# Scores of four head groups in one piece, both shifts behind one another, and the input normalised on GpSimd

**Trace summary.** How to read it: one execution, slowest core, us unless ns; L and a number is a source line. 1 busy time by engine, 2 the same in 40 slices (tenths; PEclk the granted TensorE clock), 3 DMA queues, 4 the chain that set the end, 5 groups by cost and what they waited for, 6 DMA issues and landing times. The chain is left out here.

```text
span 862.5 us, 21438 instructions
## 1 busy us (share of the span) xinstructions
PE 770.1 (89%) x6551; PEld 580.4 (67%) x6551; DVE 585.5 (68%) x1759; ACT 503.3 (58%) x1364; POOL 416.6 (48%) x736
## 2 busy tenths in 40 slices
PE   8999996898889999999978877999979888789990
PEld 3666664898557788788756653666658556569990
DVE  8899994344457888888755557999947637833433
ACT  3677773676256776776644633777754334346662
POOL 5457766000644466675353338666226713735451
PEclk9999996999999999999999986999999789979996
DMA  9999861442100000110004621000000223122215
GB/s 315 389 404 403 268 259 33 91 92 62 26 14 9 14 24 17 27 27 11 18 20 105 150 66 32 20 20 20 2 1 2 78 76 96 54 64 71 74 49 159
DMA packets 69999, 78.97 MB, mean 92 GB/s; under 512 B 13185, under 2 KB 59409, under 8 KB 69633
## 3 DMA queue, kind: packets, MB, share of 16 engines
q1 hardware_dynamic: 57392, 61.17, 22.6%
q0 software_dynamic: 6368, 13.38, 5.4%
q10 hardware_dynamic: 6128, 3.06, 1.3%
HBM read 31.61 MB, written 45.96 MB: 90 GB/s over the span
## 5 line engine op out<-in xcount | busy, mean ns | idle before, releaser
L341 POOL DMA_INDIRECT routed_region<-routed_lines,line_slots x96 | 95.9, 999 | 37.3 <-issue 24.8
L1499 PE MATMUL banks<-exps,work 128*128 128x128 f32 x718 | 105.5, 283 | 8.4 <-ACT exps L1559 6.5
L1499 PEld LDWEIGHTS banks<-exps,work 128*128 128x128 f32 x718 | 91.3, 194 | 13.8 <-ACT exps L1559 11.9
L864 ACT ACTIVATE probs_keymajor<-banks 128x512 f32<-128x512 f32 x128 | 69.6, 595 | 35.2 <-PE banks L639 35.2
L735 DVE TENSOR_REDUCE small<-banks 128x8 f32<-128x1024 f32 x64 | 77.4, 1209 | 3.2 <-PE banks L610 1.9
L279 POOL TENSOR_TENSOR small<-small,half_and_eps 128x1 f32<-128x1 f32 x128 | 73.9, 577 | 10.1
L603 PE MATMUL banks<-work 32*128 32x512 f32 x256 | 75.0, 663 | 3.2 <-DVE exps L744 3.2
L744 DVE TENSOR_TENSOR exps<-banks,small 128x1024 f32<-128x1024 f32 x64 | 77.6, 1213 | 0.3
L373 POOL DMA_INDIRECT late_results<-routed_region,line_slots x64 | 63.9, 998 | 24.7 <-issue 23.7
L639 PE MATMUL banks<-consts,exps 128*128 128x128 f32 x512 | 69.8, 280 | 1.5 <-ACT work L895 1.1
L639 PEld LDWEIGHTS banks<-consts,exps 128*128 128x128 f32 x512 | 56.9, 145 | 19.4 <-issue 13.0
(11 more groups left out here) (278 smaller groups left out, 1835.5 us busy)
## 6 DMA issues: line engine op xcount, KB each, us to landing
routed_region<-mid SPq DMA_DIRECT2D x52, 528.0 KB, 7.2
exps<-routed_region SPq DMA_DIRECT2D x125, 66.0 KB, 2.0
weights_f<-in_weights_f SPq DMA_DIRECT2D x1, 4096.0 KB, 17.2
routed_region<-work SPq DMA_DIRECT2D x63, 64.0 KB, 1.9
weights_f<-in_weights_f SPq DMA_DIRECT2D x3, 1024.0 KB, 12.5
shifted_rows<-work SPq DMA_DIRECT2D x16, 128.0 KB, 1.8
work<-expert_results SPq DMA_DIRECT2D x8, 256.0 KB, 5.3
routed_region<-routed_lines,line_slots POOLq DMA_INDIRECT x96, 2.4
```

The source lines that it names most:

```text
L341: nc.gpsimd.indirect_dma_start(k.regions[layer % 2], bass.IndirectOffsetOnAxis(k.slots[:, b, j:j + 1], 0), k.line[:, b % LINES, j, :], Non ...
L864: nc.scalar.activation(k.pT[:, g * 512:(g + 1) * 512], bank[:, PT + g % 2, :], ACT.Copy).then_inc(s.pT, 1)
L1499: last = nc.tensor.matmul(bank[:, 2 + m % 4, i * T:(i + 1) * T], tile.weights[:, m % COPIES, i * 128:(i + 1) * 128], tile.gotT[:, m % 2, : ...
```

**Starting point.**

| | us |
|---|---|
| median of 3 runs | 862.66 (860.1 to 863.28) |
| the profiled execution | 864.32 |
| its span | 862.5 |
| TensorE busy | 770.1 (89%) |
| VectorE busy | 585.5 (68%) |
| ScalarE busy | 503.3 (58%) |
| GpSimd busy | 416.6 (48%) |

**Reference program.**

```python
# B = 16 batches, T = 128 tokens, D = 128, 16 heads of DH = 8
q = layernorm(x)                      # layer 0: q itself; layer 2: q @ W_q.T + b_q
k, v = ctx, ctx                       # layer 2: ctx @ W_k.T + b_k, ctx @ W_v.T + b_v
scores = einsum('bhqd,bhkd->bhqk', qh, kh) / sqrt(8)
scores = where(dist > 64, -inf, scores)          # layer 0 only
y = einsum('bhqk,bhkd->bhqd', softmax(scores), vh)
x = x + tanh(g) * (y @ W_out.T + b_out)
```

**Modification.** TensorE issues the scores of all four head groups in one stage, once both shifts of the batch before are done. VectorE's list is reordered so that both halves of one batch are handled in one step, with the division between the second maximum and the second shift. The normalisation of the attention's input moves from VectorE to GpSimd. The product with the values is written to bank 5 instead of bank 4. All four lists have new orders and lags.

```diff
@@ -278,9 +278,9 @@
         wait(pool, sem.var_eps, n)
         nc.gpsimd.tensor_tensor(rstd[:, s, 1:2], rstd[:, s, 0:1], k.half[:, 0:1], ALU.pow).then_inc(sem.rstd, 1)
 
-    def normalise(dve, dst, src, s, n):
-        wait(dve, sem.rstd, n)
-        return nc.vector.tensor_scalar(dst, src, mv[:, s, 0:1], rstd[:, s, 1:2], ALU.subtract, ALU.mult)
+    def normalise(engine, dst, src, s, n, unit=nc.vector):
+        wait(engine, sem.rstd, n)
+        return unit.tensor_scalar(dst, src, mv[:, s, 0:1], rstd[:, s, 1:2], ALU.subtract, ALU.mult)
 
     return statistics, deviation, normalise
 
@@ -525,6 +525,7 @@
     c, cols = k.c, k.cols
     bank = k.bank
     MA, MB, PT = 6, 7, 4
+    PV = 1
     w = k.work
     qT = split(w[:, 0:256], T)
     kx = w[:, 1024:2048].rearrange("p (s j t) -> p s j t", s=2, j=HG)
@@ -591,28 +592,24 @@
 
         @block.tensor
         def _(pe):
-            def scores(first):
-                def stage(b, sl):
-                    wait(pe, s.q, b + 1)
-                    wait(pe, s.keys, b + 1)
-                    wait(pe, s.shifted, b * 2 + (first // 2 - 1))
-                    if masked and b == 0 and first == 0:
-                        pe.wait_ge(s.masked, 2)
-                    for g in range(first, first + 2):
-                        rows_ = slice(32 * g, 32 * g + 32)
-                        last = nc.tensor.matmul(bank[:, g, :], qT[rows_, sl, :],
-                                                kx[rows_, sl, :, :].rearrange("p j t -> p (j t)"),
-                                                start=True, stop=not masked)
-                    if masked:
-                        for g in range(first, first + 2):
-                            for near, far in ((0, WINDOW), (WINDOW, 0)):
-                                rows_ = slice(near, near + WINDOW)
-                                last = nc.tensor.matmul(split(bank[rows_, g, :], T)[:, :, far:far + WINDOW],
-                                                        k.maskb[rows_, near:near + WINDOW],
-                                                        split(k.maskb[rows_, 128:], T)[:, :, far:far + WINDOW],
-                                                        start=False, stop=True)
-                    last.then_inc(s.scores, 1)
-                return stage
+            def all_scores(b, sl):
+                wait(pe, s.q, b + 1)
+                wait(pe, s.keys, b + 1)
+                wait(pe, s.shifted, b * 2)
+                if masked and b == 0:
+                    pe.wait_ge(s.masked, 2)
+                last = [nc.tensor.matmul(bank[:, g, :], qT[32 * g:32 * g + 32, sl, :],
+                                         kx[32 * g:32 * g + 32, sl, :, :].rearrange("p j t -> p (j t)"),
+                                         start=True, stop=not masked) for g in range(NG)][1::2]
+                for half in range(2):
+                    for g in (2 * half, 2 * half + 1) if masked else ():
+                        for near, far in ((0, WINDOW), (WINDOW, 0)):
+                            rows_ = slice(near, near + WINDOW)
+                            last[half] = nc.tensor.matmul(split(bank[rows_, g, :], T)[:, :, far:far + WINDOW],
+                                                          k.maskb[rows_, near:near + WINDOW],
+                                                          split(k.maskb[rows_, 128:], T)[:, :, far:far + WINDOW],
+                                                          start=False, stop=True)
+                    last[half].then_inc(s.scores, 1)
 
             def output_transpose(b, sl):
                 wait(pe, s.ots, b + 1)
@@ -630,7 +627,7 @@
                     wait(pe, s.exp, b + 1)
                     for g in range(first, first + 2):
                         wait(pe, s.pT, b * NG + (g - 1))
-                        if g == 0:
+                        if g == PV:
                             wait(pe, s.ots, b)
                         if not project and b == 0 and g == 0:
                             pe.wait_ge(s.ctxT, 4)
@@ -672,7 +669,7 @@
                 for g in range(NG):
                     for j in range(HG):
                         h = g * HG + j
-                        last = nc.tensor.matmul(bank[32 * j:32 * j + 32, PT, g * T:(g + 1) * T], vpad[:, sl, h, :],
+                        last = nc.tensor.matmul(bank[32 * j:32 * j + 32, PT + PV, g * T:(g + 1) * T], vpad[:, sl, h, :],
                                                 k.pT[:, h * T:(h + 1) * T], start=True, stop=True)
                 last.then_inc(s.pv, 1)
 
@@ -709,11 +706,11 @@
                 pe.wait_ge(ld.ident, 16)
                 first_load.turn_context(pe, 0)
                 first_load.keep_busy(pe, 1)
-            walk(pe, [(out_T, 5), (scores(0), 2), (qkv, 1), (out, 5), (pv, 4), (scores(2), 2),
-                  (probs(0), 3), (output_transpose, 4), (probs(2), 3), (in_T, 0)]
+            walk(pe, [(all_scores, 1), (in_T, 0), (pv, 3), (qkv, 0), (probs(0), 2), (output_transpose, 3), (probs(2), 2),
+                  (out_T, 3), (out, 3)]
                  if project else
-                 [(pv, 3), (in_T, 0), (busy, 0), (next_T, 5), (scores(2), 1), (busy, 1), (ranks, 6), (logits, 5), (probs(0), 2),
-                  (output_transpose, 3), (probs(2), 2), (out_T, 3), (scores(0), 0), (out, 3), (context, 0)])
+                 [(next_T, 5), (in_T, 0), (busy, 0), (pv, 3), (ranks, 6), (logits, 5), (probs(0), 2), (output_transpose, 3),
+                  (probs(2), 2), (out_T, 3), (out, 3), (all_scores, 0), (context, 0), (busy, 0), (busy, 0)])
             if not project:
                 then.tensor(pe)
 
@@ -769,10 +766,6 @@
                 if not project and b == 0:
                     first_load.mask(dve)
 
-            def norm_in(b, sl):
-                wait(dve, s.xTp, b - 1)
-                norm1(dve, xh[:, sl, :], at(k.x, b), sl, b + 1).then_inc(s.xh, 1)
-
             def stats_out(b, sl):
                 wait(dve, s.added, b + 1)
                 stats2(dve, at(k.x, b), sl, b + 1, s.xh2)
@@ -789,11 +782,10 @@
             def placed(b, sl):
                 place(dve, b, bank[:, MA, 256:256 + n_gate])
 
-            walk(dve, [(shift(1), 4), (norm_in, 1), (stats_in, 0), (maximum(0), 3), (add, 6), (shift(0), 3),
-                  (maximum(1), 3), (divide, 5)]
+            walk(dve, [(maximum(0), 3), (shift(0), 3), (maximum(1), 3), (divide, 5), (shift(1), 3), (add, 5), (stats_in, 0)]
                  if project else
-                 [(shift(1), 5), (stats_in, 0), (chosen, 9), (norm_out, 8), (add, 7), (maximum(0), 4),
-                  (stats_out, 7), (shift(0), 4), (placed, 9), (maximum(1), 4), (divide, 6), (norm_in, 1)])
+                 [(maximum(0), 4), (stats_out, 7), (shift(0), 4), (maximum(1), 4), (divide, 6), (shift(1), 4), (stats_in, 1),
+                  (chosen, 8), (norm_out, 7), (placed, 9), (add, 6)])
             if not project:
                 then.vector(dve)
 
@@ -828,6 +820,10 @@
                 wait_apart(pool, k, s.pv, b - 1)
                 nc.gpsimd.tensor_copy(vpad[:, sl, :, 0:DH], split(at(vtok, b), DH)).then_inc(s.vpad, 1)
 
+            def norm_in(b, sl):
+                wait(pool, s.xTp, b - 1)
+                norm1(pool, xh[:, sl, :], at(k.x, b), sl, b + 1, nc.gpsimd).then_inc(s.xh, 1)
+
             def counted(b, sl):
                 if b < B - 1:
                     count(pool, b)
@@ -843,10 +839,10 @@
             if not project:
                 first_load.gpsimd(pool)
                 begin(pool)
-            walk(pool, [(fetched, -1), (dev_in, 0), (spread_values, 3), (spread_keys, 1), (bias, 4)]
+            walk(pool, [(fetched, -1), (spread_keys, 1), (dev_in, 0), (norm_in, 0), (spread_values, 3), (bias, 3)]
                  if project else
-                 [(dev_in, 0), (dev_out, 6), (bias, 4), (sent, 8), (spread_values, 2), (counted, 7),
-                  (spread_keys, 1), (ranking, 5)])
+                 [(spread_keys, 1), (dev_in, 0), (norm_in, 0), (dev_out, 5), (bias, 3), (spread_values, 2), (counted, 7),
+                  (ranking, 5), (sent, 8)])
             if not project:
                 then.gpsimd(pool)
 
@@ -892,7 +888,7 @@
             def outputs(b, sl):
                 wait(act, s.pv, b + 1)
                 wait(act, s.otr, b)
-                nc.scalar.activation(ots, bank[:, PT, :], ACT.Copy).then_inc(s.ots, 1)
+                nc.scalar.activation(ots, bank[:, PT + PV, :], ACT.Copy).then_inc(s.ots, 1)
 
             def logits(b, sl):
                 wait_apart(act, k, s.logits, b + 1)
@@ -910,9 +906,9 @@
             else:
                 first_load.scalar(act)
                 first_load.copy_context(act, 0)
-            walk(act, [(queries, 1), (outputs, 4), (probs_out, 3), (in_T, 0), (out_T, 4), (exps, 2)]
+            walk(act, [(exps, 2), (in_T, 0), (outputs, 3), (queries, 0), (probs_out, 2), (out_T, 3)]
                  if project else
```

(2 more changed lines are left out.)

**After the run.** The kernel now needs 1.9% more time.

The changed kernel takes 879.14 us (877.32 to 880.51, median of 10 runs), the kernel before 862.97 us (857.44 to 866.48, 10 runs on the same chip). The ratio is 1.0193 with a 95% interval of 1.0171 to 1.0214: slower by 16 us. The profiled execution of the changed kernel took 873.76 us (span 872.0 us), less than any of those ten, so its traces show less of the loss than a typical execution has; the profiled one before took 864.32 us.

The account below looks back on a forecast made before the run. The prediction held both attentions bound by VectorE and TensorE, full at once. The normalisation leaving VectorE gave 8 us; less 2 us for bubbles, GpSimd's longer round and transfers, 6 us stayed: 856.5 us, range 849 to 865.

Parts of the forecast that it names:

- only the normalisation of the input goes: VectorE, both attentions: only this instruction leaves, 0.26 us a batch in layer 2, 0.25 in layer 0; round about 6.44 us.
- the 8 us of the normalisation: VectorE, both attentions: gain from the normalisation leaving, 16 batches of two layers at 0.25 us each.
- 2 us for bubbles and GpSimd's longer round: Both attentions: deduction from the 8 us because the addition and statistics cover the scores almost, not fully; 6 us stay.
- work behind layer 0 that waits for transfers: Behind layer 0's attention: a little of the deduction, given no size of its own.
- what four groups cost: TensorE scores: all four row groups streaming together take 1.3 us, so about 0.8 us a batch leaves TensorE.
- TensorE's relief: TensorE, both attentions: about 0.8 us a batch leaves, which alone gives no time back while VectorE is full.
- The strongest way that I gave to a slower kernel: Scores take 2.2 us, loop closes in 7.4 instead of 6.70 us, about 22 us lost: 885 us; slower overall 0.18.
- the normalisation's slot: VectorE's time for normalising the attention's input: 0.26 us a batch in layer 2, 0.25 us in layer 0.
- The loop: Layer 2: last shift, next batch's scores, next maximum; closes in about 6.5 us, nearly VectorE's own 6.44.

**Why the prediction was wrong.**

I forecast 856.5 us (849 to 865) with 0.58 for faster; the kernel takes 879.1 us against 863.0.

**Main cause, missed.** I said that on VectorE "only the normalisation of the input goes", and so priced its round by taking 0.25 us off. That step failed: it took the lengths of the remaining instructions as fixed while the change gave GpSimd's list a new order. In that order GpSimd's multiplication of the keys by the head mask (1.05 us a batch, both inputs in SBUF) runs while VectorE does its short work on SBUF between two batches, and VectorE's instructions with two inputs from SBUF don't end before it does. In layer 0 the one-hot comparison takes 0.76 us instead of 0.17, in layer 2 the two additions of late results 1.19 us instead of 0.73; a batch takes 7.81 us instead of 7.50, and 7.25 instead of 6.70. With the multiplication alone moved in GpSimd's list the kernel took 869.7 us instead of 879.1, and the batch of layer 2 6.81 us: this one position accounts for 9.4 of the 16 us, what the clock (below) adds to it included. With the normalisation put back on VectorE the multiplication fell on it instead, stretched it from 0.34 to 1.35 us, and the kernel took 885.1 us.

This is what the Trainium skill states on the page "SBUF — State Buffer", section "Who interferes with whom": VectorE and GpSimd share one pair of ports under an exclusive lock, and a VectorE instruction that has two SBUF inputs, or that runs in a mode using both ports, has to wait out a GpSimd instruction that reads SBUF and was issued before it, while one with at most one SBUF input outside those modes doesn't. The trace agrees: the comparison and the late additions have two SBUF inputs and waited, while maxima and shifts, which read PSUM, kept their 1.21 us beside the same multiplication, in the kernel before and with the multiplication moved. The stretched normalisation has one SBUF input; in which mode it ran no trace shows.

**Waits I had only allowed for.** From the 8 us of the normalisation I took off 2 us for bubbles and GpSimd's longer round, with a little in it for work behind layer 0 that waits for transfers. That allowance was too small. In layer 2 the gated addition, now right behind the last shift, waits 0.23 us a batch for the output product, and a shift right behind its own maximum starts 0.11 us later: some 3.4 us over ten batches at the steady length (an estimate from these rows). With the addition put after the statistics the batch fell by just these 0.23 us, to 6.58. Where VectorE isn't full, in the first batches of layer 0, the wait for four groups of scores does show: the first three intervals between batches add up to 23.1 us instead of 20.7.

Behind the attention of layer 0 another 2.7 us go. GpSimd's new list sends a batch's rows to the experts at its end; when the last batch's slots are known, five transfers are still to be issued instead of three, at 1.27 us each, and the first expert matmul comes 11.6 us after the last slots instead of 8.9. With the multiplication of the keys moved it is 11.6 us all the same, so this is one part of the 5 us by which that kernel stays above the one before (869.7 against 864.7 us). That the place of the sending in the list causes it is read from the traces; no run put it back alone.

**The clock, not considered.** The changed kernel's ten executions had a mean granted clock of 0.934 to 0.941 of TensorE's full speed. The profiled one, at 0.948, took 873.8 us; the profiled one before, at 0.947, took 864.3, and the one with the multiplication moved, at 0.947, 867.9. At nearly the same clock the loss is thus 9.4 us, and the other 6 to 7 of the 16 come with the lower clock; of what the moved multiplication gave back, about 6 us remain at the same clock (these are single executions, and executions of one kernel differ by some us at one clock). In layer 2 the granted clock was 0.83 between 545 and 565 us, where it was 1.00 before (1.00 is the upper of its two levels, 2.4 GHz; the lower is 1.2): it had risen to 1.00 and fell to 0.52 between 555 and 560 us, after 5 us in which TensorE was busy for 3.2. Two unread matmuls a batch in TensorE's waits brought the time to 874.3 us and the mean clock to 0.947 to 0.949, with the same 7.26 us for a steady batch. I had counted the TensorE work that left as harmless. This term isn't independent of the others: with the multiplication moved, the clock was 1.00 from 545 to 625 us without any filler.

**Right: what four groups cost.** I put the scores of all four groups at 1.3 us and said that TensorE's relief alone returns no time while VectorE is full. They take 1.14 us, no more than the 1.13 us of a pair, so 1.12 us a batch leave the scores; I had written 0.8, where my own figures give 2 x 1.13 - 1.3 = 0.96. The Trainium skill says on "TensorEngine Tiling (Array Packing)", section "Key Properties", that different tiles of the array can load weights and multiply in parallel; the trace agrees, with eight passes in the time of four. No run merged the scores alone, so that their relief by itself gives no time back stays argued. The strongest way that I gave to a slower kernel, scores of 2.2 us and 885 us in all, came near the time by a mechanism that did not happen: that was luck.

**Right in size, but of little use: the normalisation's slot.** Moved to GpSimd alone, with all other orders as before, it shortened a batch of layer 2 from 6.70 to 6.44 us, the 0.26 us read from the trace. The 8 us that I made of it were too much even so: in layer 0, where TensorE was busy for 20.00 of 20.00 us, the batch fell from 7.50 to 7.44 us only, and in layer 2 only about ten of the sixteen batches run at the steady length. That kernel took 862.7 us (median) against 864.7, and the ratio with its interval, 0.9967 to 1.0043, shows no difference.

**The loop.** The scores of a batch can't start before the last shift of the batch before, and the next maximum waits for them. I had this loop closing in about 6.5 us; by the changed kernel's rows it would close in 6.50, below its batch of 7.25 us, so it isn't what made that batch long. With the multiplication moved and the gated addition put between the first maximum and the first shift, inside the loop, it closed in 6.67 us and held the batch there. In the orders tried, the merged scores brought layer 2 no lower than 6.58 us, against 6.70 before, while the kernel with only the normalisation moved, and the scores still in two stages, ran at 6.44.

**What to carry to other kernels.**

When a change reorders GpSimd's work, lay its long instructions beside VectorE's by time and ask for each pair whether the VectorE instruction takes its inputs from SBUF, two of them above all: here a 0.17 us comparison came to cost 0.76, and a normalisation with one such input 1.35 us instead of 0.34. Put long GpSimd instructions beside VectorE's reads of PSUM; here moving one entry in each of GpSimd's two lists was worth 9 us, part of it through TensorE's clock. Look also at what a list does last: the work behind it waits for that. And before relieving an engine, look at which loops its stages now close: the two-stage scores let the next batch's first half start under the second half's shift, and the merged ones gave that away for TensorE time that, with VectorE full, returned nothing that a run showed.

**What the runs showed of the hardware.**

- A VectorE comparison of 128x16 values with both inputs in SBUF took 0.17 us, and 0.76 us where it started 0.33 us after a GpSimd multiplication of 1.05 us with inputs in SBUF. VectorE's maxima and shifts of 128x1024, which read PSUM, kept their 1.21 us beside the same multiplication.
- Scores of four groups on 32 rows each (eight passes of 512 columns, float32) took 1.14 us; those of two groups (four passes) 1.13 us.
- The normalisation of 128x128 float32 values takes 0.80 us on GpSimd and 0.34 us on VectorE.
- Added TensorE work made the kernel faster: 879.1 to 874.3 us with 384 unread columns a batch in layer 2, at a mean granted clock of 0.947 to 0.949 instead of 0.934 to 0.941.
- VectorE's normalisation of the output (128x256) took 0.56 us beside GpSimd's indirect transfers in the kernel with the keys moved, 0.40 us in the changed kernel. What exactly it waits for wasn't tried.
